# Router scatters whole rows to expert slots one chunk deeper, and the expert stage is unrolled and reordered

## The edit

In phase B the sync engine also clears a new DRAM table `slot_rows` of 10240 rows, in 16 transfers of 640 rows. Phase C writes the token's number into a column of the row and scatters the whole row (2064 bytes) to its slot, in place of storing it in token order. Residual, statistics and normalisation run two chunks ahead, where they ran one ahead, the projection three ahead; the normalisation moves from VectorE to ScalarE, the transposes of the next chunk stand ahead of the counting, and all four chunks of the heads' output have buffers. Phase D loads the rows of a pair in one plain transfer, has no gathers, and is written out for all 16 pairs. TensorE does gate and up of both experts, then the transposes of the next pair, then down; down takes the two experts in turn inside the loop over the halves of F.

```diff
+                def clear_slots(quad):
+                    n = SLOTS // QUADS
+                    dst = dram["slot_rows"][bass.ds(quad * n, n)].rearrange("(n p) r -> p n r", p=P)
+                    sp.dma_start(dst, empty[:].to_broadcast([P, n // P, ROW])).then_inc(slots_out, 16)
...
+                        if lu % 4 == 2:
+                            clear_slots(step * 2 + q)
...
-        att_t = sb("att_t", [P, 2, KD, CH])
+        att_t = sb("att_t", [P, CPB, KD, CH])
...
                     sp.wait_ge(base_ok, after(b, k))
-                    sp.wait_ge(gate_ok, after(b, k))
-                    sp.dma_start(dram["rows"][bass.ds(row, CH)].rearrange("(t p) n -> p t n", p=P), rows[:, k]).then_inc(rows_out[k], 16)
                     sp.dma_start(out[bass.ds(row, CH)].rearrange("(t p) n -> p t n", p=P), rows[:, k, :, DM:2 * DM]).then_inc(rows_out[k], 16)
...
                 def root(b, k):
                     pool.wait_ge(stats_ok, after(b, k, CT))
                     pool.tensor_tensor(var_eps[:, k % 2, :], mv[:, k % 2, :, 1], eps_sb[:], ALU.add).then_inc(eps_ok, 1)
+                    pool.tensor_tensor(neg_mean[:, k % 2, :], no_mean[:], mv[:, k % 2, :, 0], ALU.subtract).then_inc(neg_mean_ok, 1)
                     pool.wait_ge(eps_ok, after(b, k))
                     pool.tensor_tensor(rstd[:, k % 2, :], var_eps[:, k % 2, :], neg_half[:], ALU.pow).then_inc(rstd_ok, 1)
+                    pool.wait_ge(rstd_ok, after(b, k))
+                    pool.wait_ge(neg_mean_ok, after(b, k))
+                    pool.tensor_tensor(shift[:, k % 2, :], neg_mean[:, k % 2, :], rstd[:, k % 2, :], ALU.mult).then_inc(shift_ok, 1)
...
                 def chunk(b, k, last):
 
-                    pool.wait_ge(token_in[k], b * 16 + 16)
-                    pool.wait_ge(slot_ok, after(b, k))
                     if not (last and k + 2 >= CPB):
                         root(*nxt(b, k, 2))
+                    pool.wait_ge(base_ok, after(b, k))
+                    pool.wait_ge(gate_ok, after(b, k))
+                    pool.wait_ge(token_ok, after(b, k))
+                    pool.wait_ge(slot_ok, after(b, k))
                     if not (last and k + 3 >= CPB):
                         add_bias(*nxt(b, k, 3))
                     for t in range(CT):
                         pool.indirect_dma_start(
-                            dram["slot_token"], bass.IndirectOffsetOnAxis(ap=slot[:, k, t:t + 1], axis=0),
-                            token_no[:, k, t:t + 1], None, bounds_check=SLOTS - 1, oob_is_err=False).then_inc(scattered[k], 16)
+                            dram["slot_rows"], bass.IndirectOffsetOnAxis(ap=slot[:, k, t:t + 1], axis=0),
+                            rows[:, k, t, :], None, bounds_check=SLOTS - 1, oob_is_err=False).then_inc(scattered[k], 16)
...
                 def chunk(b, k, last):
-                    logits(b, k)
-                    if not (last and k + 2 >= CPB):
-                        project(*nxt(b, k, 2))
+                    more = not (last and k == CPB - 1)
+                    if more:
+                        transpose(*nxt(b, k))
                     count(b, k)
-                    if not (last and k == CPB - 1):
-                        transpose(*nxt(b, k))
+                    if more:
+                        logits(*nxt(b, k))
+                    if not (last and k + 3 >= CPB):
+                        project(*nxt(b, k, 3))
...
+                def normalise(b, k):
+                    act.wait_ge(shift_ok, after(b, k))
+
+                    act.wait_ge(rows_out[k], b * 16)
+                    act.wait_ge(scattered[k], b * (16 * CT))
+                    for t in range(CT):
+                        act.activation(rows[:, k, t, 0:DM], resid[:, k % 2, t, :], ACT.Identity, bias=shift[:, k % 2, t:t + 1],
+                                       scale=rstd[:, k % 2, t:t + 1]).then_inc(norm_ok, 1)
+
                 def chunk(b, k, last):
+                    if not (last and k == CPB - 1):
+                        copy_t(*nxt(b, k))
                     act.wait_ge(below_ok, after(b, k))
                     act.activation(expd[:, k % 2], below_top[:, k % 2], ACT.Exp).then_inc(exp_ok, 1)
-                    if not (last and k == CPB - 1):
-                        copy_t(*nxt(b, k))
-
+                    if not (last and k + 2 >= CPB):
+                        normalise(*nxt(b, k, 2))
...
-                def normalise(b, k):
-                    dve.wait_ge(rstd_ok, after(b, k))
-
-                    dve.wait_ge(rows_out[k], b * 32)
-                    for t in range(CT):
-                        dve.tensor_scalar(rows[:, k, t, 0:DM], resid[:, k % 2, t, :], mv[:, k % 2, t, 0:1], rstd[:, k % 2, t:t + 1],
-                                          ALU.subtract, ALU.mult).then_inc(norm_ok, 1)
...
+                    dve.wait_ge(token_in[k], b * 16 + 16)
+                    dve.wait_ge(scattered[k], b * (16 * CT))
+                    dve.tensor_copy(rows[:, k, :, TOKEN_COL], token_no[:, k]).then_inc(token_ok, 1)
...
-                    more = not (last and k == CPB - 1)
-                    n = nxt(b, k)
+                    more = not (last and k + 2 >= CPB)
+                    n = nxt(b, k, 2)
+                    top_logit(b, k)
+                    compare(b, k)
+                    mark(b, k)
+                    choose(b, k)
+                    one_hot(b, k)
                     if more:
                         residual(*n)
-                    top_logit(b, k)
-                    if more:
                         row_stats(*n)
-                    compare(b, k)
-                    if more:
                         dve.wait_ge(stats_raw, after(*n, CT))
-                    mark(b, k)
+                    gate(b, k)
                     if more:
                         row_moments(*n)
-                    choose(b, k)
-                    one_hot(b, k)
-                    gate(b, k)
-                    if more:
-                        normalise(*n)
                     counts(b, k)
-                    if more:
-                        base(*n)
                     own(b, k)
                     slots(b, k)
+                    if not (last and k == CPB - 1):
+                        base(*nxt(b, k))
...
-        def loops(eng, pair):
-            with eng.Fori(0, STEPS - 1) as s:
+        def loops(pair):
+            for s in range(STEPS):
                 for k in range(RING):
-                    pair(s, k, False)
-            for k in range(RING):
-                pair(STEPS - 1, k, True)
+                    pair(s, k, s == STEPS - 1)
...
-                def load_tokens(s, k):
-                    src = dram["slot_token"][bass.ds(s * (RING * PS) + k * PS, PS)].rearrange("(p b) a -> p (b a)", b=NB)
-                    sp.dma_start(tokens[:, k, :], src).then_inc(tokens_in[k], 16)
-
+                def load_rows(s, k):
+                    src = dram["slot_rows"][bass.ds(s * (RING * PS) + k * PS, PS)].rearrange("(p b) r -> p b r", b=NB)
+                    sp.dma_start(rows[:, k], src).then_inc(rows_in[k], 16)
+
+                sp.dma_start(ident[:], dram["ident"]).then_inc(const_in, 16)
                 for k in range(RING):
-                    load_tokens(0, k)
-                sp.dma_start(ident[:], dram["ident"]).then_inc(const_in, 16)
+                    load_rows(0, k)
+
                 def pair(s, k, last):
                     if last:
                         return
@@ -1418,57 +1434,32 @@
                     sp.wait_ge(down_ps, after(s, k, NB))
                     experts.load(sp, dram, s + 1, k)
 
-                    sp.wait_ge(scattered[k % 2], s * (RING // 2 * NB * 16) + (k // 2 + 1) * NB * 16)
-                    load_tokens(s + 1, k)
-
-                loops(sp, pair)
+                    for n in range(NB * k + NB - 2, NB * k + NB):
+                        sp.wait_ge(result_ok[n % 2], s * (RING * NB // 2) + n // 2 + 1)
+                    load_rows(s + 1, k)
...
-                def gather(s, k):
-                    for i in range(NB):
-                        pool.indirect_dma_start(rows[:, k, i, :], None, dram["rows"],
-                                                bass.IndirectOffsetOnAxis(ap=tokens[:, k, i:i + 1], axis=0),
-                                                bounds_check=T - 1, oob_is_err=False).then_inc(rows_in[k], 16)
-
-
-                for k in range(3):
-                    pool.wait_ge(rows_set, k + 1)
-                    pool.wait_ge(tokens_in[k], 16)
-                    gather(0, k)
-
                 def pair(s, k, last):
                     for i in range(NB):
                         n = NB * k + i
+                        if i == 0:
+                            pool.wait_ge(tokens_ok, after(s, k))
                         pool.wait_ge(result_ok[n % 2], s * (RING * NB // 2) + n // 2 + 1)
-                        if not last:
-                            carry_wait(s, k, i)
```

(86 more changed lines are left out.)

54 lines of the change are left out of this document (24 added, 30 removed).

## The computation

```python
xt = layernorm(h).reshape(T, H)
probs = softmax(xt @ w_router)
top1 = argmax(probs); gate = probs[top1]
pos = cumsum(one_hot(top1), axis=0)[arange(T), top1] - 1
accepted = pos < C
slot = where(accepted, top1 * C + pos, E * C)
buf = zeros((E * C + 1, H)).at[slot].set(xt)
buf = buf[:E * C].reshape(E, C, H)
y = einsum(silu(einsum(buf, w_gate)) * einsum(buf, w_up), w_down)
out_tok = where(accepted, y.reshape(E * C, H)[slot] * gate, 0.0)
out = h + (xt + out_tok)
```

## Where the time went without the edit

| | us |
|---|---|
| median of 3 runs | 3720.62 |
| lowest, highest | 3711.52, 3730.62 |
| the profiled execution, its time | 3709.54 |
| its span | 3707.8 |
| phase A ends, about | 360 |
| phase C runs, about | 3100 to 3323 |
| first transpose of phase D | 3346.75 |
| TensorE busy in the span | 3367.7 (91%) |
| VectorE busy | 2950.1 (80%) |
| ScalarE busy | 2445.1 (66%) |
| GpSimd busy | 655.8 (18%) |
| mean DMA rate | 72 GB/s |

### One profiled run, no edit

One profiled execution on the slowest core, in us unless ns is written; L12 is line 12 of the kernel. 1 busy time (PEld: TensorE's weight loads), 2 busy tenths in 40 slices (PEclk: granted clock), 3 DMA queues, 4 the chain that ended last, 5 costly groups with the idle time before them and its releaser, 6 DMA issues. The chain is left out here.

```text
span 3707.8 us, 81405 instructions
## 1 busy us (share of the span) xinstructions
PE 3367.7 (91%) x27520; PEld 1442.6 (39%) x27520; DVE 2950.1 (80%) x3192; ACT 2445.1 (66%) x4516; POOL 655.8 (18%) x871
## 2 busy tenths in 40 slices
PE   7994999999999999999999999999999995756777
PEld 3441333333333333333333333333333334544555
DVE  5776899999989989997999899889999954762112
ACT  3430788888878878887888788788888891001111
POOL 7870000000000000000000000000000002545444
PEclk9995999999989999998999999999999997768889
DMA  6884202021111202020211112020202004674332
GB/s 207 257 254 92 53 15 64 23 50 35 43 36 38 59 15 59 20 59 14 60 35 40 36 42 47 27 59 14 65 21 53 14 19 138 190 210 124 112 123 74
DMA packets 239227, 268.32 MB, mean 72 GB/s; under 512 B 50587, under 2 KB 170948, under 8 KB 235496
## 3 DMA queue, kind: packets, MB, share of 16 engines
q1 hardware_dynamic: 223488, 233.77, 23.5%
q0 software_dynamic: 15360, 29.50, 2.7%
HBM read 159.56 MB, written 111.88 MB: 73 GB/s over the span
## 5 line engine op out<-in xcount | busy, mean ns | idle before, releaser
L858 DVE TENSOR_REDUCE max_parts<-ps_m 128x2 f32<-128x1024 f32 x2048 | 2489.9, 1224 | 209.7 <-PE ps_m L714 196.7
L843 ACT ACTIVATE probs<-ps_s 128x512 f32<-128x512 f32 x4096 | 2214.7, 596 | 350.5 <-PE ps_s L745 282.6
L745 PE MATMUL ps_s<-queries,keys 51*128 51x512 f32 x4096 | 1531.7, 457 | 60.2 <-ACT probs L843 36.7
L714 PE MATMUL ps_m<-keys,queries 48*128 48x512 f32 x4096 | 1530.5, 460 | 44.4 <-DMA queries<-halves_q 30.1
L762 PE MATMUL ps_o<-probs,vals 128*32 128x256 f32 x16384 | 1332.4, 398 | 0.0
L745 PEld LDWEIGHTS ps_s<-queries,keys 51*128 51x128 f32 x4096 | 621.4, 188 | 925.8 <-issue 855.0
L714 PEld LDWEIGHTS ps_m<-keys,queries 48*128 48x128 f32 x4096 | 612.2, 190 | 98.3 <-DVE max_parts L858 52.8
L762 PEld LDWEIGHTS ps_o<-probs,vals 128*32 128x32 f32 x16384 | 324.9, 108 | 752.5 <-issue 751.1
L678 POOL TENSOR_TENSOR heads_out<-weighted,recip_rows 128x512 f32<-128x512 f32 x64 | 82.2, 1284 | 2310.1 <-DMA recip_rows<-recip_rows_dram 2310.1
L1553 DVE TENSOR_TENSOR hidden<-ps_u,silu 128x320 f32<-128x320 f32 x64 | 31.4, 492 | 222.9 <-PE ps_u L1489 146.8
L1532 ACT ACTIVATE silu<-ps_g 128x320 f32<-128x320 f32 x64 | 27.8, 437 | 167.7 <-PE ps_g L1489 157.2
(11 more groups left out here) (104 smaller groups left out, 1800.9 us busy)
## 6 DMA issues: line engine op xcount, KB each, us to landing
rows<-rows_c SPq DMA_DIRECT2D x16, 1032.0 KB
vext<-val SPq DMA_DIRECT2D x64, 256.0 KB, 4.4
halves_q<-parts SPq DMA_DIRECT2D x64, 256.0 KB
halves_k<-parts SPq DMA_DIRECT2D x64, 256.0 KB
keys<-halves_k SPq DMA_DIRECT2D x32, 512.0 KB
queries<-halves_q SPq DMA_DIRECT2D x128, 128.0 KB
vals<-vext SPq DMA_DIRECT2D x32, 512.0 KB
recip_rows<-recip_rows_dram SPq DMA_DIRECT2D x64, 256.0 KB
```

Of the source, the lines that this page charges most:

```text
L714: mm = pe.matmul(ps_m[m % 2][:, h, :], queries_r[rows, par, qt, p, t * P:(t + 1) * P], keys_r[rows, par, p, c * 512:(c + 1) * 512], start= ...
L745: pe.matmul(ps_s[bank][:], keys_r[rows, par, p, k * P:(k + 1) * P], queries_r[rows, par, qt, p, :], start=True, stop=True).then_inc(scores ...
L843: act.activation(probs[:, n % RING, :], ps_s[bank][:], ACT.Exp, scale=SCALE).then_inc(probs_ok[bank], 1)
L858: dve.tensor_reduce(max_parts[:, lu % 2, :, p, t, c], ps_m[m % 2][:], AX.X, ALU.max).then_inc(maxima_ok[m % 2], 1)
```

## Forecast, written ahead of the run

The prediction took TensorE as the limit in phase D, with one hole a pair, and in phase C once VectorE is relieved. 3720 less 100, 38 and 6, plus 3, is about 3580 us; range 3545 to 3635.

## On the chip

The edit saved 4.6% of the run time.

The kernel after takes 3541.88 us (median of 9 runs, 3523.71 to 3555.94), the kernel before 3715.77 us (median of 10 runs, 3684.53 to 3730.62): a ratio of 0.9537 with a 95% interval of 0.9507 to 0.9568, 174 us less. The profiled execution after has a span of 3534.5 us, 173.3 us less than before.

A forecast was written before the change was run, and what follows sets the result against it.

The forecast's parts named there:

- hole behind the transposes: Phase D: TensorE waits for ScalarE's copy, from 3521.0 to 3526.43, while GpSimd issues gathers; the change removes them.
- Phase D, forecast 100 us: Phase D: about 15 intervals times 9 us, less what the last pairs already had, saves 100 us.
- a pair without the hole at 14.8 us: Phase D: a pair falls from 24.0 to 14.8 us; 82 instructions near the end, one pair, took 15.0 us.
- The transposes' new place: Phase D: the change puts the transposes ahead of down, named beside the removal of the gathers; no size of its own.
- A shorter down: Phase D: down, 5.61 us, may overlap its two experts better, by an estimated 1 us.
- Phase C, forecast 38 us: Phase C: a chunk falls from 13.6 to 11.2 us, saving 38 us over 16 chunks.
- TensorE sets the pace, 11.2 us a chunk: Phase C: with VectorE's chain off the loop, TensorE, busy 10.55 us a chunk at clock 0.75, limits a chunk to 11.2 us.
- VectorE's relief: Phase C: VectorE, busy 10.79 us a chunk, loses the normalisation, 4 times 941 ns or 3.8 us a chunk.
- The start of phase D, forecast 6 us: Start of phase D: TensorE idles 31.92 us; without the table, clearing of buffers and gathers, 6 us less.
- Clearing the table in phase B, forecast 3 us of loss: Phase B: clearing the 21 MB table runs beside TensorE with DMA mostly idle, costing 0 to 5 us; 3 in the sum.
- The way to the slower side: Phases C, D: late scattered rows, row loads and clearing keep pairs at 24 us, about 3740 us; slower given 0.02.

The follow-up runs named there:

- the later trace: The kernel before, unchanged, traced again on another chip than the runs compared with it: one run of 3648.15 us, with 281.8 us from first to last down.

## Afterwards

### Why the prediction was right in direction and missed its range

**The main cause is that phase D no longer issues gathers on GpSimd.** Phase D, from first to last down, gave 103.2 of the 173.3 us, phase C 53.2. Taking only the gathers out of the kernel before made it 39.6 us faster (3664.89 to 3625.3 us, 95% interval 19 to 47 us) and gave 242.2 us from first to last down matmul, where a trace of the kernel before on another chip has 281.8. Putting only gathers back into the kernel after, into a buffer that nothing reads, lengthened that time by 39.6 us (226.0 to 265.6). Without gathers TensorE had no hole behind the transposes even in the old loop and the old order: ScalarE's copy started 0.64 us after the transposes began, where it took 2.04 us in one trace of the kernel before and 6.47 us in another. These two traces differ by 48.1 us in phase D (329.9 and 281.8 us). The kernels' medians differ by 174 us in the first comparison (ratio 0.9537) and by 115 us in a later one (ratio 0.9670), with phase D of the kernel after at 226.0 us in both. So the runs show 39.6 us of the gathers; that the other 48.1 us of the first comparison are theirs too is read from the longer hole and was not tested. By the later trace, phase D gave 55.8 us and phase C 48.0. Why the hole is longer in one execution than in the other wasn't found. Part of it compounds: after idling 6.1 us TensorE ran the first eight matmuls of a gate part in 4.28 us at a granted clock of 0.51, and 2.42 us at 1.00 in the same pair; the granted clock of phase D was 0.89 with the long holes, 0.98 with the short ones, 1.00 without.

**Phase D, forecast 100 us, measured 103.2: right, with the right reason.** The prediction read a pair without the hole at 14.8 us from the last pairs of the kernel before; it takes 14.84 us. The hole was put down to GpSimd's gathers, as the runs show. The size holds for the trace that it was read from: against the later trace the same change is worth 55.8 us, little over half of the forecast. The transposes' new place, named beside the gathers, matters little: in the kernel before it saved 7.5 us of 281.8. The loop form cost 17.5 us beside the gathers (281.8 to 264.3 when written out, on two chips; the medians of one chip differ by 22.7 us) and 0.9 us without them. Loop form and both orders together are worth 16.2 us once the gathers are gone (242.2 to 226.0). A shorter down, forecast as 1 us a pair, is 4.54 us where it was 5.61.

**Phase C, forecast 38 us, measured 53.2: the term that was mis-sized.** The step that failed was "TensorE sets the pace, 11.2 us a chunk". It took TensorE's busy time at the clock of before, 10.55 us a chunk at 0.75. In the kernel after the granted clock was 0.83, with TensorE busy for 83 of 100 us and not 74, and its busy time in a chunk of 9.58 us is 7.9 us (82.72% of it), so it isn't the limit. GpSimd and VectorE are nearly full: GpSimd is busy for 83.52 of 100 us and its four scatters, the small operations and the bias addition follow one another with gaps of 0.15 to 0.3 us, and VectorE is busy for 89.63 of 100 us. With the bias work cut a chunk fell to 8.73 us, and with the normalisation back on VectorE it rose to 10.62 us. The first of these runs relieves both engines, so which of the two sets the pace alone isn't shown. VectorE's relief was right as a step, but smaller than the 3.8 us taken for it: its busy time in a chunk went from 10.5 us (80.03% of 13.11) to 8.6 us (89.63% of 9.58). The 941 ns that the prediction multiplied by four is a mean over operations with a median of 428 ns, of which one in four waits beside GpSimd's bias addition; in the kernel after another VectorE operation waits there. The move of the normalisation is worth 1.04 us of the 3.53 us gained in a chunk. The other 2.5 us came with the rest of the new phase C; its parts were not separated.

**The start of phase D, forecast 6 us, measured 14.8.** From the last slot number to the first transpose took 19.2 us instead of 29.5, and from there to the first down 14.8 instead of 19.3. The prediction counted the clearing of the buffers and the first gathers within TensorE's idle time ahead of the first transpose, 31.92 us; that time fell to 20.73 us, by 11.2. It left out the first pair, which ran while GpSimd still issued the gathers of the two pairs behind it, up to 3356.95 us, 10 us after the first transpose. In the later traces the stretch from first transpose to first down took 17.4 us in the kernel before, 15.0 us with only its gathers taken out, and 15.4 to 16.1 us in the kernel after and its variants, so by these traces the gathers account for some 2 us of it. Taking the gathers out of the kernel before didn't bring the first transpose forward (32.8 us after the last slot number), because there it waited for the identity matrix, whose load stood behind the four loads of rows; the change puts that load first.

**Clearing the table in phase B, forecast 3 us of loss, cost nothing that shows.** Phase C began 1.8 us earlier than before, but this start differs more between executions than such a cost: it lies at 3083.5 to 3107.4 us in traces without the clearing and at 3089.0 to 3108.2 us with it. The sum of the forecast was 141 us; by the two first traces these three terms add 15, 9 and 5 us to it, and phase D 3 us, which is their 173 us. The range ended 3 us short: it allowed for each term falling short, hardly for three exceeding at once.

**The way to the slower side, that transfers would hold phases C and D, didn't happen.** DMA engines were 0.74 busy in phase C at 247 GB/s and 0.64 in the middle of phase D at 225 GB/s, with TensorE idle there for 1.0 us of 60. The loads of whole pairs landed 8.2 us after their issue (the median), about three pairs ahead of their use.

### What to carry to other kernels

Where GpSimd issues gathers in a loop, look at how long after a producer's instruction its consumers on other engines start, not only at whether the gathered rows arrive in time: rows fetched three pairs ahead still cost 2.6 us or more a pair here. If each row is written once and its place is known when it is written, scatter the whole row there and read it back with plain transfers. When a stage is relieved of its limit, add up every engine's work for one step, GpSimd's too (about 1.28 us for each indirect transfer here), and don't price TensorE at the clock that it had while it was waiting. Before you price an operation by its mean, look at the shortest and the median one: more than half of the normalisation's 941 ns was a wait beside another engine's operation, and a wait of that kind stayed when the normalisation moved.

### What the runs showed of the hardware that was not expected

**Releases by TensorE reach ScalarE and VectorE late while GpSimd issues gathers.** In the kernel before, written out, this timeline shows it within one pair:

```profile
3424.61 2.32 PE L1476 MATMUL ps_g<-rows_td,w_gate 128*128 128x320 f32 x8
...
3426.76 2.32 PE L1476 MATMUL ps_u<-rows_td,w_up 128*128 128x320 f32 x8
...
3427.25 0.44 ACT L1520 ACTIVATE silu<-ps_g 128x320 f32<-128x320 f32 x1 [1.26 <-issue]
3428.33 1.00 POOL L1430 DMA_INDIRECT rows_d<-rows,tokens_d  x1 [0.31 <-issue]
...
3429.40 0.44 ACT L1520 ACTIVATE silu<-ps_g 128x320 f32<-128x320 f32 x1 [1.71 <-DMA token_no<-in_tokens]
3430.89 0.89 DVE L1541 TENSOR_TENSOR hidden<-ps_u,silu 128x320 f32<-128x320 f32 x2 [7.12 <-DMA token_no<-in_tokens]
```

The second gate result was complete at about 3426.8, when the up part began, and its silu started at 3429.40, 2.6 us later; earlier in the same pair, before the gathers begin at 3423.05, the same silu starts 0.20 us after the up part (3420.85, 3421.05). The scatters, indirect transfers too, did not do this in the written-out form: in the kernel after the silu started 0.21 us after the up part (3317.84, 3318.05) between two of them. In the loop form, with a small GpSimd multiplication between the scatters, it started 0.9 us after (3338.09, 3338.99).

Gathers are not the only case. Phase C of the kernel after, a loop with four scatters a chunk and no gathers, has a late release too:

```profile
3153.87 0.25 PE L1189 MATMUL ps_c<-onehot,all_ones 128*128 128x32 bf16 x4
...
3158.64 0.29 DVE L1304 TENSOR_TENSOR places<-ps_c,carry 128x128 f32<-128x128 f32 x1 [1.89 <-remote]
```

VectorE waits only for the counting matmuls there; these end at 3154.1, it was free from 3156.75, and it began at 3158.64. Over 16 chunks it idled so 7 times, for 7.9 us in all. By what path these releases are delayed, the traces don't show: the releaser that the profile names beside the gathers is a transfer of phase C that was long done.

**A VectorE operation stretched sixfold beside a GpSimd addition.** The operation that marks the top expert took 283 ns in the kernel before (3150 to 3300 us) and 1756 ns in the kernel after, where GpSimd's bias addition now runs beside it:

```profile
L1110 POOL TENSOR_TENSOR emb_bias<-emb_c,b_o 128x1024 f32<-128x1024 f32 x12 | 31.3, 2612 | 4.8 <-DVE slot L1321 4.2 <-DVE rows_c L1266 0.5
L1226 ACT ACTIVATE rows_c<-resid,shift_c,rstd_c 128x256 f32<-128x256 f32 x52 | 27.0, 592 | 91.8 <-POOL shift_c L1121 91.8
L1280 DVE SCALAR_TENSOR_TENSOR marked<-is_top,expert_no 128x128 f32<-128x128 f32 x12 | 21.1, 1756 | 0.0
```

(Groups by line, 3100 to 3230 us: busy us, mean ns, idle before and what ended it.) In one chunk of the kernel after the addition runs from 3139.73 to 3142.86 us and the marking from 3141.30 to 3143.02; in the next the addition from 3150.06 to 3152.41 and the marking from 3150.49 to 3152.57. With the bias work cut to one column the marking took 281 ns. The operation reads two operands from SBUF, and so does the addition. The second row is the normalisation on ScalarE, 592 ns each.

In the kernel before, the addition ran beside the normalisation instead, four operations of VectorE in each chunk (minimum, median and maximum, ns):

```profile
L1237 DVE TENSOR_SCALAR rows_c<-resid,mv_c,rstd_c x64: 400/428/2458, 3103.2 to 3305.3; 128x256 f32<-128x256 f32 x64
```

One of a chunk's four takes about 2.4 us, the others about 0.43 us. So a wait of this kind, about 2 us a chunk, was there before the change too, and moved from the normalisation to the marking. The Trainium skill says of this, in "SBUF — State Buffer", section "SBUF: two separate sides", that VectorE and GpSimd share one pair of ports, which a VectorE instruction with two SBUF inputs and a GpSimd instruction that reads SBUF can't use at once: whichever starts first holds it to its end, while ScalarE has ports of its own. The trace agrees: the marking ends 0.16 us after the addition in both chunks.
